# Splitting the down-projection weights before the first gates instead of after them, in a two-FFN attention block

**Profile.** The page is one execution under the profiler, slowest core; times in us unless marked ns, Lnnn a source line. Parts: engine busy times, 40 slices in busy tenths (PEclk is TensorE's granted clock), DMA queues, the critical chain, the costliest instruction groups (busy, mean ns, idle before and its releaser), DMA issues.

```text
span 2271.0 us, 39607 instructions
## 1 busy us (share of the span) xinstructions
PE 2232.8 (98%) x12188; PEld 1899.0 (84%) x12188; DVE 1562.2 (69%) x3539; ACT 934.4 (41%) x2313; POOL 576.8 (25%) x642
## 2 busy tenths in 40 slices
PE   8989999999999999999999999999999999999998
PEld 7978888888888888887788978888888888888887
DVE  7656666676666666667787666666666666666677
ACT  6543333443444333343365533333333333333334
POOL 5322222122221222212154332222222222222212
PEclk9999999999999999999999999999999999999999
DMA  4023333332233333333422223333322333333221
GB/s 160 16 73 112 112 112 103 112 88 84 75 103 111 109 112 112 103 115 99 157 81 94 63 58 83 82 82 82 82 80 80 82 82 82 82 82 82 79 71 75
DMA packets 217434, 207.11 MB, mean 91 GB/s; under 512 B 144288, under 2 KB 172832, under 8 KB 215328
## 3 DMA queue, kind: packets, MB, share of 16 engines
q1 hardware_dynamic: 196928, 162.32, 25.6%
q10 hardware_dynamic: 20448, 44.04, 5.8%
HBM read 101.45 MB, written 54.53 MB: 69 GB/s over the span
## 4 chain that ended last, share of the span: by engine, by line
PE 88%; DVE 5%; issue 2%; DMA 2%; ACT 1%; POOL 1%; SPq 1%; ACTq 0%; DVEq 0%; POOLq 0%
PE ps L756 71%; PE ps L1108 6%; PE ps L835 5%; PE ps L1064 2%; PE ps L770 1%; DVE stage L1977 1%; PE ps L782 1%; DVE arena L1641 1%; PE ps L1071 1%; ACT arena L1270 1%; DVE negmax L1967 1%; DVE stats L1650 0%; PE ps L784 0%; DVE xacc L1989 0%; DMA xpre<-in_x 0%
## 5 line engine op out<-in xcount | busy, mean ns | idle before, releaser
L756 PE MATMUL ps<-arena 128*128 128x512 f32 x3264 | 877.1, 404 | 8.1 <-DVE xacc L1743 4.9
L1641 DVE TENSOR_TENSOR arena<-ps,arena 128x512 fp32r<-128x512 f32 (+2 forms) x920 | 536.1, 598 | 453.6 <-ACT arena L1270 453.2
L1270 ACT ACTIVATE arena<-ps 128x512 fp32r<-128x512 f32 (+2 forms) x920 | 469.2, 526 | 786.4 <-PE ps L756 429.6
L756 PEld LDWEIGHTS ps<-arena 128*128 128x128 f32 x3264 | 578.5, 188 | 118.9 <-issue 9.8
L756 PE MATMUL ps<-zT,arena 128*128 128x512 f32 (+1 forms) x1746 | 438.2, 394 | 1.4 <-DVE ropeT L1641 0.8
L1534 ACT ACTIVATE stage<-ps,negmax 128x128 f32<-128x128 f32 (+6 forms) x512 | 259.5, 507 | 347.2 <-DVE negmax L1967 343.4
L1989 DVE TENSOR_TENSOR xacc<-ps,xacc 128x512 f32<-128x512 f32 x512 | 350.9, 685 | 74.7 <-PE ps L756 65.8
L756 PEld LDWEIGHTS ps<-zT,arena 128*128 128x128 f32 x1746 | 320.9, 188 | 74.0 <-issue 2.1
L2223 POOL TENSOR_TENSOR stage<-stage,pos_tab 128x512 f32<-128x512 f32 (+1 forms) x66 | 83.1, 1259 | 982.0 <-ACT stage L1270 955.9
L756 PE MATMUL ps<-keyT,arena 128*128 128x128 f32 (+6 forms) x1536 | 326.7, 321 | 4.8 <-ACT stage L1534 2.6
L756 PEld LDWEIGHTS ps<-keyT,arena 128*128 128x128 f32 x1536 | 256.9, 189 | 54.7 <-issue 17.3
(11 more groups left out here) (95 smaller groups left out, 1603.9 us busy)
## 6 DMA issues: line engine op xcount, KB each, us to landing
kept_out<-arena SPq DMA_DIRECT2D x16, 2048.0 KB, 6.4
arena<-arena SPq DMA_DIRECT2D x248, 128.0 KB, 3.0
arena<-kept_out ACTq DMA_DIRECT2D x30, 1024.0 KB, 5.7
stage<-in_wo SPq DMA_DIRECT2D x16, 1024.0 KB, 6.1
stage<-stage SPq DMA_DIRECT2D x248, 64.0 KB, 2.0
kept_q<-arena SPq DMA_DIRECT2D x16, 768.0 KB, 7.5
arena<-kept_q ACTq DMA_DIRECT2D x32, 384.0 KB, 3.4
out<-xacc SPq DMA_DIRECT2D x15, 512.0 KB, 2.7
```

The costliest lines, as they stand in the source:

```text
L756: last = nc.tensor.matmul(dst, w, m, start=start and n == 0, stop=stop and n == len(passes) - 1, skip_group_check=skip)
L1270: return nc.scalar.activation(dst, src, ACT.Copy)
L1641: return nc.vector.tensor_tensor(dst, src, part.bitcast(F32), ALU.subtract)
```

**Timings so far.**

- time, median of 3 runs: 2271.92 us (2269.55 to 2272.77)
- profiled execution: time, span: 2272.77 us, 2271.0 us
- PE (TensorE) busy: 2232.8 us, 98%
- PEld (weight load): 1899.0 us, 84%
- DVE (VectorE): 1562.2 us, 69%
- ACT (ScalarE): 934.4 us, 41%
- POOL (GpSimd): 576.8 us, 25%
- granted TensorE clock, mean: 0.998
- DMA, mean: 91 GB/s

**Computes.**

```python
def ffn(x, router_w, router_b, A, Bm):          # E=8 experts, R=16, top 2
    flat = x.reshape(-1, x.shape[-1])
    probs = softmax(flat @ router_w.T + router_b)
    topv, topi = top_k(probs, 2)
    gates = topv / sum(topv)
    w = zeros((N, E)).at[arange(N)[:, None], topi].add(gates)
    h = einsum('nd,erd->ner', flat, A)
    hw = h * w[:, :, None]
    return einsum('ner,eor->no', hw, Bm) * (8.0 / R)

x = x + 0.5 * ffn(layernorm(x), ...)
x = x + latent_attention(layernorm(x), ...)
x = x + 0.5 * ffn(layernorm(x), ...)
```

**Modification.** The split of the down weights is moved ahead: on ScalarE from step 4 to step 3 of each stage; on GpSimd from the head of step 5, where it waited for the first gated rows (`hw_ready`), to the end of step 3 in stage 0 and to the end of the drain (after the eighth tile's layernorm and `add_h` of the fifth tile) in stages 1 and 2. TensorE's wait for the split moves from the first down-projection to the end of step 5. The pieces of the latent weights are spread over other steps, none of which is a multiple of 4, and their wait for `hw_ready` goes.

```diff
@@ lat_at
-            at = [{1: (0,), 2: (1,), 3: (2,), 5: (3,), 6: (4, 5), 7: (6, 7)},
-                  {6: (0,), 8: (1,), 9: (2,), 10: (3,), 12: (4,), 13: (5,), 14: (6,), 15: (7,)}][s]
+            at = [{1: (0,), 2: (1,), 4: (2,), 5: (3,), 6: (4,), 7: (5, 6, 7)},
+                  {5: (0,), 6: (1,), 7: (2,), 9: (3,), 10: (4,), 11: (5,), 13: (6,), 14: (7,)}][s]
@@ tensor, ffn_down
-                if f in F0:
-                    pe.wait_ge(bm_hi, F0.index(f) + 1)
-                    pe.wait_ge(bm_lo, F0.index(f) + 1)
@@ tensor, ffn_step
                 if i == 5:
+                    pe.wait_ge(bm_hi, s + 1)
+                    pe.wait_ge(bm_lo, s + 1)
                     return
@@ scalar, ffn_step
-                if i == 4:
+                if i == 3:
                     split_bm(s)
@@ gpsimd, ffn_step
-                if i == 5:
-
-                    pool.wait_ge(hw_ready, F0[s] // HT + 1)
-                    split_bm(s)
                 add_h(F0[s] + i)
@@ gpsimd, ffn_step
                     for j in range(1, 3):
                         ln_lat(s, j)
+                if i == 3:
+                    split_bm(s)
@@ gpsimd, ffn_step
                 for n in lat_at(s, i):
-                    if i % HT == 0:
-
-                        pool.wait_ge(hw_ready, (F0[s] + i) // HT)
@@ gpsimd, drained
                     if i >= 3:
                         add_h(F0[s] + i - 3)
+                    if i == NT - 1:
+                        split_bm(s)
```

**Effect.** The kernel now needs 0.62% more time.

The changed kernel takes 2286.15 us (median of 4 runs, 2282.5 to 2287.45) against 2270.95 us for the kernel before (4 runs): ratio 1.0062, 95% interval 1.0051 to 1.0075. It is slower, by 15.2 us. All 21 runs of the changed kernel on record have a median of 2285.02 us (2282.36 to 2288.85), and 15 later runs of the kernel before have 2272.45 us (2268.82 to 2275.12): by these larger samples the change costs 12.6 us, which lies inside that interval. The profiled execution took 2287.03 us, with a span of 2285.2 us and a mean granted clock of 0.995.

The account below looks back on a forecast made before the run. The tensor engine, busy 98% of the span, was taken as the bound, so only its short stops counted: 1.9, 1.4 and 1.4 us make 4.7, less about 1, leaving 3.6 on 2271.9: 2275.5 us, range 2271 to 2279.5.

Parts of the forecast that it names:

- within 0.2%: Whole kernel: the time stays within 0.2% of the time before, the case "same", chance 0.56.
- The late chain: First gates of each feed-forward stage: GpSimd's moved split stalls two-operand vector operations, delaying the first gated rows, 4.7 us in all.
- Its size: Gate chain delay per stage: about 1.9 us in the first, 1.4 us in the second, 1.4 us in the third.
- the end of the split: Second feed-forward stage: GpSimd's split would run from about 1166.2 to 1168.5 us.
- the selection of the top two: Second stage's gate chain: this operation would start near 1168.5 instead of 1167.12 us, the chain ending 1.4 us later.
- The microsecond of credit: About 1 us taken off for second-stage latent weights split earlier, loads behind them going earlier, and overlap.
- The missing term: TensorE behind the gate pauses: the forecast counted only its stops and held no term for its clock.
- slower: Whole kernel: the changed kernel takes longer than before, beyond the "same" case, chance 0.38.

**Why the prediction was wrong.**

The time came out at 2286.15 us, 15.2 us slower than before; I had forecast 2275.5 us, with a range of 2271 to 2279.5 and "within 0.2%" as the likeliest case. The cause, as measured, has two parts of about the same size. GpSimd's split of the down weights holds up VectorE's gate chain, so that the first gated rows of the three feed-forward stages come 6.0 us late in all. And behind the longer pauses that this makes, TensorE runs at half clock for 6.8 us in each stage. I had only the first part.

**The late chain: right in kind.** I said that GpSimd's split of the down weights, moved into VectorE's gate chain, would hold up every chain operation with two operands in SBUF until it ended. It does: the comparison took 2.50 us beside the split in stage 0 instead of 0.58, and in stages 1 and 2 the copy under a mask took 2.51 us instead of 0.46 and 0.45. A reduction with one operand, beside GpSimd's split of a piece of the latent weights, kept its 0.42 us. With GpSimd's split alone put back, and everything else of the change kept, the kernel took 2273.96 us against 2272.45 before (ratio 1.0007, interval 0.9998 to 1.0017). The Trainium skill, SBUF — State Buffer, section "SBUF: two separate sides", describes this as an exclusive lock on a port pair that VectorE and GpSimd share, held for the whole instruction by whichever starts first; a VectorE operation with two SBUF inputs needs it only against a GpSimd operation that reads SBUF. By that rule such a VectorE operation waits until the split ends, and this trace agrees (it ended 0.28 us behind the split).

**Its size: mis-sized.** I took 1.9, 1.4 and 1.4 us for the three stages; the first gated rows came 1.4, 2.4 and 2.2 us later, counted from the start of their stage: 6.0 us instead of 4.7. I had the end of the split right in stage 1: forecast 26.7 us after the stage's first transposition (1168.5), found 26.7 (1170.08). The step that failed here is which operation would be standing there. I let the selection of the top two start at once when the split ended, but it was the masked copy, two operations earlier in the chain, that stood and ended 0.3 us behind the split; the reduction of 0.42 us was then still to come. That is 0.8 us more in each of stages 1 and 2, and in stage 1 the last operation of the chain took another 0.2 us longer. In stage 0 the forecast of 1.9 us is what the comparison beside the split lost (2.50 us instead of 0.58), and the latent piece behind it cost 0.6 us more; but the kernel before already lost 1.0 us there to a latent piece (another comparison took 1.44 us instead of 0.41), which the change takes away, and my sum left this out. With the chain sized as measured the forecast would have been about 2278 us, still inside the range.

**The microsecond of credit: not found.** I took off 1 us for earlier latent weights and for overlap (4.7 less 1 is 3.7; the 3.6 is a slip that changes nothing). With the latent weights in their new places and GpSimd's split in the old one the kernel was 1.5 us slower than before, with an interval that includes no difference, and not faster.

**The missing term: TensorE's clock.** My sum had TensorE resume at full speed once the gated rows were there. It did not, and this step, a cost put at nothing without a reason, is what took the time out of the range. After pauses of 2.88, 2.66 and 2.44 us the granted clock fell from 1.00 to 0.50 (from 2.4 to 1.2 GHz) for 6.8 us in each stage, 20.4 us in all, and the same 12188 instructions kept TensorE busy 6.8 us longer. This is about half of the loss. With ten dummy products put into each pause the chain was as late as in the changed kernel, the clock stayed at 1.00, and the stages cost 6.6 us over the kernel before instead of 15.3: the clock accounts for 8.7 us in the traces. By the medians of the whole kernel (2280.23 us, 9.3 us slower than before) it is 5.9 us; with the larger samples, in which the change costs 12.6 us, it is 3.3 us. Executions of one kernel differ by up to 6.5 us here, and a trace shows one of them. The mean granted clocks of the runs give an estimate between these: over 22 runs of the kernel before, with means from 0.997 to 1.000, the time rises by 1.9 us for each 0.001 that the clock is lower, and the mean is 0.9985 there and 0.9955 over the 21 runs of the changed kernel, which makes 5.7 us. So the clock's part lies between 3 and 9 us, most likely near 6, and is not shown to be larger than the late chain's. And it needs nothing of the change: when the kernel before had its chain lengthened by four repeated reductions (1.78 us), with the split in its old place, the clock fell in all three stages too and it took 2282.78 us, 10.3 us slower (ratio 1.0049, interval 1.0032 to 1.0067). The Trainium skill, TensorE: Matmul & The Clock Gate, section "Part 1: The HAM clock gate (the "warmup" mystery)", says that the granted clock has two states, half and full rate, and that recent activity of TensorE decides between them; the stretches here agree, with 0.50 and 1.00 where one state fills a stretch.

**The signs that I passed over.** The kernel before has dummy products of its own on TensorE at the end of stage 2, and they fill the last gate pause, 2.84 us of them, with the granted clock at 1.00 throughout. And the trace of before holds a stretch at half clock already, at a pause of 2.75 us (142.5 to 145.3 us) near the start of the first attention:

```profile
142.00:146.00 4.00, 1.25 (x6) 0.78 (x5) 2.20 (x5) 0.87 (x2) 0.00 (x0) 0.87 0.52 117
146.00:150.00 4.00, 3.94 (x15) 2.66 (x14) 1.83 (x3) 1.79 (x3) 0.72 (x1) 0.70 0.14 35
```

Both were signs that a pause of this length can have a second price.

**The range.** I gave "slower" 0.38 and set the top at 2279.5. The top was the late chain of 4.7 us with some noise. The trace of before could have given the clock's term a lower bound: its stretch at half clock in the first attention lasted about 3.4 us (0.79 granted over 8 us), in which 1.7 us of work is lost; three of them add 5 us, and the sum would have been near 2281 us.

What stays open: how long the clock stays at half varies between kernels with like pauses (6.8 us in each stage of the changed kernel; 3.4, 3.4 and 6.8 us with the down-weight split moved and the latent weights in their old places; 3.4 us in each with the longer chain), and the runs don't tell why. So a sum can hold the term but not place it to a microsecond. With the pauses filled by ten products the medians are 9.3 us above the kernel before, where the late rows explain 6.3; the other 3 us are not accounted for, beyond the spread of the runs. Whether a shorter split, or one cut into pieces, could go into the chain at no loss wasn't tried.

**What to carry to other kernels.**

Before a GpSimd operation with SBUF operands is moved, find the first VectorE operation with two SBUF inputs that meets it in its new place, and count the chain from there only behind the end of the GpSimd operation. Then ask what TensorE's pause grows to: here pauses of 2.2 to 3.4 us before the gated rows were followed by several microseconds at half clock, which cost about as much as the growth of the pauses. A few dummy products that end inside such a pause kept the clock at full, but count them by a measured time (each float32 product was two passes of 0.116 us here).

**What the hardware showed that I had not expected.**

- The stall goes both ways a little: the split took 2.55 to 2.57 us in the chain, and 2.37 to 2.38 us in its old place. In the chain, a VectorE comparison with two SBUF operands was still running for the first 0.3 us of the split; whether that is the reason was not tested.
- Two pauses of the same length need not have the same effect. In the first attention TensorE stood 1.37 us for ScalarE in both kernels, on the same operation. In the kernel before half clock followed, in the changed kernel not; the first row is of the former (from 158 us), the second of the latter (its pause lies some 3.5 us later, so from 162 us):

```profile
158.00:162.00 4.00, 4.00 (x15) 2.86 (x15) 1.37 (x5) 1.76 (x7) 2.91 (x4) 0.58 0.00 0
```

```profile
162.00:166.00 4.00, 4.00 (x20) 3.05 (x19) 2.89 (x9) 1.61 (x6) 3.25 (x5) 1.00 0.00 0
```

- The first attention of the changed kernel was 3.4 us shorter in its trace than before, with the same program. Most of that is in two places: it had one stretch at half clock where the kernel before had two (each about 3.4 us, 1.7 us of work), and its wait for the output weights' load was 1.36 instead of 2.75 us.
